# The order of two VectorE tasks behind the fourth hidden unit of an mLSTM and gated-MLP block

**Profile.** How to read it: one execution, slowest core, us unless ns; L and a number is a source line. 1 busy time by engine, 2 the same in 40 slices (tenths; PEclk the granted TensorE clock), 3 DMA queues, 4 the chain that set the end, 5 groups by cost and what they waited for, 6 DMA issues and landing times.

```text
span 3186.3 us, 61575 instructions
## 1 busy us (share of the span) xinstructions
PE 3062.1 (96%) x22408; PEld 2230.8 (70%) x22408; DVE 1917.7 (60%) x4361; ACT 1121.5 (35%) x2142; POOL 762.0 (24%) x1127
## 2 busy tenths in 40 slices
PE   1499999999999999999999999999999999999999
PEld 1377777777777777777777777777777777777776
DVE  5665665665665665665665665665665655665655
ACT  3433333333333333333333333333333333333332
POOL 3322222222222222222222222222222222222222
PEclk9799999999999999999999999999999999999999
DMA  5000000000000000000000000000000000000000
GB/s 218 7 14 7 7 13 13 13 13 7 7 13 13 13 13 7 7 13 13 13 13 7 7 13 13 13 13 7 7 13 13 13 13 7 7 13 13 13 13 7
DMA packets 20333, 51.08 MB, mean 16 GB/s; under 512 B 1506, under 2 KB 1634, under 8 KB 18274
## 3 DMA queue, kind: packets, MB, share of 16 engines
q1 hardware_dynamic: 20322, 50.95, 4.3%
HBM read 34.16 MB, written 16.78 MB: 16 GB/s over the span
## 4 chain that ended last, share of the span: by engine, by line
PE 78%; DVE 11%; issue 6%; ACT 3%; POOL 1%; ACTq 0%; POOLq 0%; DVEq 0%
PE work L1007 17%; PE work L1005 16%; PE work L1006 16%; PE acc L1007 6%; PE acc L1006 6%; PE acc L1005 6%; DVE arena L831 3%; DVE arena L830 3%; PE o_bank L1085 3%; PE o_bank L1144 2%; PE work L1150 2%; DVE arena L878 2%; DVE arena L881 1%; ACT arena L636 1%; PE s_bank L1132 1%
## 5 line engine op out<-in xcount | busy, mean ns | idle before, releaser
L532 POOL TENSOR_TENSOR arena<-arena 128x256 f16<-128x256 f32 x512 | 348.6, 681 | 1727.5 <-ACT arena L646 1727.5
L1005 PE MATMUL work<-xt,parts_u 128*128 128x256 f16 x2048 | 558.2, 273 | 0.0
L1006 PE MATMUL work<-xt,parts_u 128*128 128x256 f16 x2048 | 558.2, 273 | 0.0
L1007 PE MATMUL work<-xt,parts_u 128*128 128x256 f16 x2048 | 558.2, 273 | 0.0
L1005 PE MATMUL work<-xt,parts_g 128*128 128x256 f16 x2048 | 558.2, 273 | 0.0
L1006 PE MATMUL work<-xt,parts_g 128*128 128x256 f16 x2048 | 558.2, 273 | 0.0
L1007 PE MATMUL work<-xt,parts_g 128*128 128x256 f16 x2048 | 558.2, 273 | 0.0
L878 DVE SCALAR_TENSOR_TENSOR arena<-arena,work 128x256 f32<-128x256 f32 x512 | 214.9, 420 | 538.1 <-ACT arena L642 534.9
L642 ACT ACTIVATE arena<-work,unscale 128x256 f32<-128x256 f32 x512 | 241.1, 471 | 587.2 <-PE work L1007 586.8
L646 ACT ACTIVATE arena<-arena 128x256 f16<-128x256 f32 x512 | 213.3, 417 | 597.3 <-DVE arena L881 597.3
L1006 PE MATMUL acc<-parts_d,arena 128*128 128x512 f16 x1024 | 388.1, 379 | 0.0
(11 more groups left out here) (213 smaller groups left out, 5483.3 us busy)
## 6 DMA issues: line engine op xcount, KB each, us to landing
arena<-x_dram SPq DMA_DIRECT2D x33, 512.0 KB, 3.4
out_dram<-arena SPq DMA_DIRECT2D x32, 512.0 KB, 2.8
parts_u<-w_g_dram SPq DMA_DIRECT2D x4, 1024.0 KB, 14.8
parts_d<-w_u_dram SPq DMA_DIRECT2D x4, 1024.0 KB, 22.6
arena<-w_d_dram SPq DMA_DIRECT2D x4, 1024.0 KB, 9.9
arena<-w_qk_dram SPq DMA_DIRECT2D x1, 1024.0 KB, 5.1
arena<-w_v_dram SPq DMA_DIRECT2D x1, 1024.0 KB, 7.2
arena<-w_o_dram SPq DMA_DIRECT2D x1, 1024.0 KB, 9.2
```

Source lines behind the costliest of these rows:

```text
L532: g.tensor_tensor(hh[:, j % HB, 1, :], tt[:, j % 2, :], hh[:, j % HB, 0, :], ALU.subtract).then_inc(h_ready, 1)
L1005: t.matmul(dst, w[0], a[0], start=first, stop=False, skip_group_check=True)
L1006: t.matmul(dst, w[0], a[1], start=False, stop=False, skip_group_check=True)
L1007: return t.matmul(dst, w[1], a[0], start=False, stop=last, skip_group_check=True)
```

**Starting point.**

| | before |
|---|---|
| median of three executions | 3189.67 us (3189.17 to 3191.54) |
| the profiled execution: its own time, its span | 3187.99 us, 3186.3 us |
| granted TensorE clock, mean, share of full speed | 0.992 |
| TensorE matmul busy (PE) | 3062.1 us, 96% |
| VectorE busy (DVE) | 1917.7 us, 60% |
| ScalarE busy (ACT) | 1121.5 us, 35% |
| GpSimd busy (POOL) | 762.0 us, 24% |

**Reference program.**

```python
xn = layernorm(x)                                   # x: (8, 1024, 512) float32
q, k, v = xn @ Wq.T, xn @ Wk.T, xn @ Wv.T           # 8 heads; 32, 32 and 64 columns a head
i, f = 15*tanh((xn @ Wig.T + big)/15), 15*tanh((xn @ Wfg.T + bfg)/15)
# for every token t and every head, in order of t (the mLSTM scan):
m_new = max(log_sigmoid(f) + m, i)
F, I = exp(log_sigmoid(f) + m - m_new), exp(i - m_new)
C, n = F*C + (I*k) v^T, F*n + I*k
h = (q*s) C / (max(|(q*s) n|, exp(-m_new)) + EPS)
...
h_out = sigmoid(xn @ Wog.T) * (norm_per_head(h) * gamma)
out = x + h_out @ Wout.T + (silu(xn @ Wg.T) * (xn @ Wu.T)) @ Wd.T     # 2048 hidden features
```

**Patch.** In the table that all engines read, the two steps behind the fourth unit change places. Of the two, `stack3` has work for VectorE alone, so the lists of TensorE, ScalarE and GpSimd stay as they were; VectorE does the two operations that make `we_r` (lines 895 and 897) ahead of the six copies (lines 830 and 831) of the fourth head of each group.

```diff
--- before.py
+++ after.py
@@ -82,7 +82,7 @@
 AFTER[0] = ["stack0"]
 AFTER[1] = ["stack1"]
 AFTER[2] = ["stack2", "stats"]
-AFTER[3] = ["stack3", "wT"]
+AFTER[3] = ["wT", "stack3"]
 AFTER[4] = ["wbc", "kT", "es0"]
 AFTER[5] = ["o0", "mean_var"]
 AFTER[6] = ["es1", "pv0", "xn0"]
```

**Predicted.** The prediction took TensorE as the bound. Removing its wait before `wbc` saves 0.28 to 0.4 us in each of 32 blocks, 9 to 13 us, taken as 11 us, giving 3179 us, range 3174 to 3187 us.

**Outcome.** New time over old: 0.9964, so close to no change.

The changed kernel takes 3179.09 us, median of seven executions (3177.90 to 3180.01), where the kernel before takes 3190.02 us beside it (3188.59 to 3191.79): 10.9 us less, ratio 0.9964 with a 95% interval of 0.9954 to 0.9974, which is 8.3 to 14.7 us.

What follows compares the result with a forecast made beforehand.

Steps and rivals of the forecast that it cites:

- What bounds the kernel: TensorE, busy for 96% of the span; its only recurring wait, for the split weights before `wbc`, is 9.0 us over 32 blocks.
- The size of the wait: Ahead of `wbc` in each block: 0.25 us saved by the bracket, up to about 0.4 us if `wbc` follows closely.
- The upper part of the term: Up to about 0.4 us a block, if `wbc` follows the last `down(2)` matmul by about 0.22 us, start to start.
- the middle of the term: The gain taken over 32 blocks at `wbc`: 11 us, out of 9 to 13 us.
- The copies come later, but not too late: The six copies end at about 1200.07; the score matmuls reading them start at about 1200.95, 0.9 us later, without waiting.
- The next limit: The fifth unit's bank, freed at 1200.98 by line 881, allows nearly the whole 0.4 us a block and no more.
- The other side: Copies beside GpSimd and ScalarE stretch VectorE's list by 1 us, delaying the next unit: about 3207 us; slower had chance 0.04.

**Why the prediction was right.**

**What bounds the kernel.** The prediction said that TensorE is the bound and that in the blocks only one of its waits recurs, 9.0 us in 32 blocks for the split weights `we_r` ahead of `wbc`, so that making them earlier takes this wait away. Shown: with the split first the kernel takes 10.9 us less, and the wait is gone. This wait is the main cause of the outcome. With only two of the six copies put behind the split the kernel took 3179.45 us, with VectorE's busy time as before (1918.4 us). With `wbc` put behind the transposes of k instead, and VectorE's copies and split untouched, it took 3178.07 us. With two more copies ahead of the split it took 17.3 us more, and the wait grew by 17.8 us. In every one of these the time went with the wait, and not with VectorE's work.

**The size of the wait.** The prediction put the gain of a block at 0.25 us by the idle time that the trace shows ahead of `wbc`, up to about 0.4 us if `wbc` followed the matmul ahead of it at 0.22 us from start to start; it took 0.28 to 0.4 us, without saying where the 0.28 comes from, and 11 us in all. Measured: 0.29 us in each block but the first (from one `wbc` to the next 95.41 us, where it was 95.70). The upper part of the term was too large: `wbc` starts 0.31 us behind that matmul even when its data has been ready for 2.0 us. In the block looked at the distance from start to start fell by 0.63 - 0.31 = 0.32 us, and the way from `wbc` to the next unit grew by 0.03 us (1.36 us for 1.33). So the middle of the term, 11 us in 32 blocks or 0.34 us in each, was too large by 0.05 us a block.

**Luck in the total.** The blocks gave 9.0 us, where 11 were forecast. Of the 10.0 us between the two profiled spans the other 1.0 us lies ahead of the first block's transposes of `we`, where nothing had changed, and that start moved by up to 2.3 us among the traces of six kernels. The medians differ by 10.9 us with an interval of 8.3 to 14.7 us, which the 9.0 us of the blocks fit as well as the 11 of the forecast. That 10.9 met 11 so closely is partly luck.

**The copies come later, but not too late.** The prediction said that the six copies would end 0.9 us ahead of the score matmuls. In the block looked at they ended 1.2 us ahead (1196.04 against 1197.22). The first block is the exception, and the prediction, which counted all 32 blocks alike, left it out: there `wbc` came 1.07 us closer to the matmul ahead of it, but the scores waited 0.3 us for the copies and the next unit 0.5 us for its bank, and from `wbc` to that unit it took 2.49 us where it was 1.33. So the first block gained nothing.

**The next limit.** The prediction said that the bank of the fifth unit, freed by line 881, would allow nearly the whole 0.4 us and no more: it had the release at 1200.98 us and the unit right behind the scores at 1201.15, so 0.17 us behind the release. There was more room: the release ended 0.50 us ahead of the unit (1196.94 against 1197.44). Two things made the room. First, a unit can start closer behind the release: with two more copies, 0.49 us, behind the split it started 0.06 us behind it in every block, and the kernel took 3182.48 us, only 3.4 us more than the changed kernel, 0.08 us in each of the later periods. Second, VectorE's list became shorter: from line 881 of the fourth unit to that of the fifth it took 3.51 us where it was 3.74, and the prediction had left the release at its old time. With only two copies behind the split that stretch kept its 3.74 us and the release ended 0.27 us ahead of the unit. So the bank is the limit that comes next, as was said, but with its distance mis-sized.

**The other side.** The way to a slower kernel, given a chance of 0.04, was that copies would stretch VectorE's list by 1 us beside GpSimd. They didn't: one copy of each six met GpSimd's subtraction before and after, and it now took 0.68 us instead of 0.78 us.

**What to carry to other kernels.**

An engine that is idle 40% of the time can still be late with one small result. Look for the wait that recurs once in each iteration on the bounding engine, and see what stands in the producer's list ahead of the operation that ends it; work whose reader comes later can go behind. Once the result is ready before its reader's turn, being earlier still brings nothing: moving two copies was worth as much as moving six, and so was a later reader. Then find the next release in the same list: it tells how much more work the freed place can hold. Compare the time per iteration as well as the total, and look at the first iteration by itself, since its waits can be others.

**What the runs showed of the hardware.**

A copy of 32x512 float16 elements on VectorE takes 0.28 us, but one that starts while GpSimd subtracts (line 532, 0.67 us) is done only some 0.15 us after that subtraction: 1195.28 + 0.79 = 1196.07 against 1195.25 + 0.67 = 1195.92 with one pair of copies behind the split, and 1194.11 + 0.68 = 1194.79 against 1193.96 + 0.67 = 1194.63 in the changed kernel. The later the copy starts within the subtraction, the less it loses. All 128 such copies in the trace of the changed kernel end 0.14 to 0.16 us after the subtraction; the 32 copies that start 0.10 us ahead of a subtraction take their 0.28 us. The Trainium skill, on the page "SBUF — State Buffer", section "SBUF: two separate sides", says that VectorE in a two-port mode and GpSimd share one pair of ports as an exclusive lock, which the first to start holds for its whole instruction. Where GpSimd was first, the copies agree with that rule; whether they run in such a mode isn't shown. Where the copy was first, by 0.10 us, it ran for another 0.18 us beside the subtraction, which took 0.71 us and so only 0.04 us more than its usual 0.67: a wait for the whole rest of the copy isn't seen there, though times on GpSimd are rough. No run here took the subtraction away, so the lock is argued and not shown.

`wbc` followed the matmuls of `down(2)` at 0.31 us from start to start, where float16 matmuls of 512 columns follow each other at 0.22 us. Its weights are float32, but other matmuls with float32 weights follow at 0.22 us too, so that alone isn't the reason. Two places in the changed kernel, each behind the last matmul of a `down`: the transposes of `we` (line 1102), whose weights are float32 too, and `wbc` (engine PEld is the load of the weights):

```profile
1191.72 0.38 PE L1007 MATMUL acc<-parts_d,arena 128*128 128x512 f16 x1
1191.73 0.36 PEld L1102 LDWEIGHTS work<-ident,arena 72*128 72x128 f32 x2
1191.94 0.29 PE L1102 MATMUL work<-ident,arena 72*128 72x72 f32 x2
```

```profile
1195.56 0.10 PEld L1007 LDWEIGHTS acc<-parts_d,arena 128*128 128x128 f16 x1
1196.08 0.29 PEld L1109 LDWEIGHTS work<-we_r,spread 40*128 40x128 f32 x2 [0.42 <-issue]
```

The load of the transposes starts 0.21 us ahead of its matmul, during the matmul before, and that matmul follows at 0.22 us; the load of `wbc` starts only with its own matmul at 1196.08. Both distances, 0.22 and 0.31 us, are the same in all 32 blocks. With `wbc` put behind the transposes of k, its load started with its matmul as well, yet it followed the last transpose at 0.20 us in the 31 later blocks. Why the load of `wbc` isn't started ahead stays open. The steps differ in rows (72 and 40) and in the type that the program gives them (float32 and its `F32R`), and no run tells these apart.

How soon TensorE follows a release differs as well. In the kernel before, `wbc` starts 0.15 us behind the end of the split in every block; with the split first and two more copies, the unit starts 0.06 us behind the release of its bank in every block. This too stays open.
